# Two graph layers over one adjacency matrix: a row's tiles in three runs by kind

### What is the reference?

```python
# x: (8192, 128), adj: (8192, 8192), both float32
neigh = adj @ x
x = layernorm(x + x @ W_self.T + neigh @ W_neigh.T + b)              # layer 0
A_t = adj + eye;  D = A_t.sum(axis=1);  D_inv = where(D > 0, D ** -0.5, 0)
HW = x @ W.T + b
x = layernorm(x + relu(D_inv[:, None] * A_t * D_inv[None, :] @ HW))  # layer 1
```

### Which lines change?

In rows 4 to 15 the row's list was: eight F tiles, then D, L and (while there are any) F in turn. It becomes: all F tiles, then all D tiles, then all L tiles. The F, D and L tiles of a row number 12, 4 and 4 in rows 4 to 7; 8, 8 and 8 in rows 8 to 11; 4, 12 and 12 in rows 12 to 15. The row's last F or D tile, which the end-of-row work counts from, is now the last D, with all L tiles of the row behind it. The steps at which GpSimd loads the spilled blocks back are written by the stores of L sums that they wait for.

```diff
@@ row_steps
-    mixed = fresh[:8]
-    for n, step in enumerate(double):
-        mixed += [step, late[n]] + fresh[8 + n:9 + n]
-    return mixed + fresh[8 + len(double):]
+    return fresh + double + late
@@ gpsimd block
             held_by = {col: t for t, col in held}
+            stored = GROUPS[len(GROUPS) - NB // SB][-1]
             full = {SB * u + SB - 1: len(GROUPS) - NB // SB + 2 + u for u in range(NB // SB - 1)}
...
                 for at, col in held:
-                    if t == max(at + 2, END0[NB - 2] + 9) and col < NB - 1:
+                    if t == max(at + 2, stored + 4) and col < NB - 1:
                         x1_back_in(at, col)
...
-                if t == END0[NB - 1] + 4:
+                if t == GROUPS[-1][-1] + 5:
                     low_back_in(END0[NB - 1], NB - 1, len(GROUPS), s_lowlast)
```

### What does the profiler show before the change?

How to read it: one execution, slowest core, us unless ns; L and a number is a source line. 1 busy time by engine, 2 the same in 40 slices (tenths; PEclk the granted TensorE clock), 3 DMA queues, 4 the chain that set the end, 5 groups by cost and what they waited for, 6 DMA issues and landing times.

```text
span 1486.5 us, 16469 instructions
## 1 busy us (share of the span) xinstructions
PE 1458.8 (98%) x6498; PEld 1196.4 (80%) x6498; DVE 1074.6 (72%) x906; ACT 879.9 (59%) x621; POOL 270.1 (18%) x269
## 2 busy tenths in 40 slices
PE   7999999999999999999999999999999999999996
PEld 6877778888888888888888888888888888777875
DVE  5888887778686758567585756756755755789997
ACT  5667665656565546455464544544544544677886
POOL 0013111202020202020020200200200231344554
PEclk9999999999999999999999999999999999999999
DMA  9999999889998978789797888887887899998995
GB/s 361 337 363 365 368 376 345 331 326 338 325 348 302 347 273 324 284 269 337 272 343 263 299 276 265 298 289 262 295 287 262 292 390 339 343 352 330 382 356 193
DMA packets 73629, 472.16 MB, mean 318 GB/s; under 512 B 8928, under 2 KB 9568, under 8 KB 20304
## 3 DMA queue, kind: packets, MB, share of 16 engines
q1 hardware_dynamic: 62880, 440.76, 80.4%
q0 software_dynamic: 10672, 30.35, 6.4%
HBM read 452.99 MB, written 17.83 MB: 317 GB/s over the span
## 4 chain that ended last, share of the span: by engine, by line
PE 85%; DVE 5%; DMA 5%; ACT 2%; issue 2%; POOL 0%; SPq 0%; ACTq 0%; DVEq 0%
PE acc L586 30%; PE acc L592 15%; PE own L586 13%; PE late L586 12%; PE own L592 7%; PE late L592 6%; DMA raw<-tiles 4%; DVE a_lo L344 4%; ACT a_hi L221 2%; PE acc L600 1%; PE late L622 1%; DVE stats L350 1%; DMA out<-h 1%; PE late L579 0%; DMA x<-x_t 0%
## 5 line engine op out<-in xcount | busy, mean ns | idle before, releaser
L344 DVE TENSOR_TENSOR a_lo<-raw,a_hi 128x2048 fp32r<-128x2048 f32 x416 | 950.0, 2289 | 381.3 <-ACT a_hi L221 378.4
L221 ACT ACTIVATE a_hi<-raw 128x2048 fp32r<-128x2048 f32 x416 | 797.8, 1918 | 578.0 <-PE own L586 245.2
L586 PE MATMUL acc<-a_hi,z_lo 128*128 128x512 f32 x1024 | 405.8, 396 | 2.6 <-ACT a_hi L221 2.6
L586 PE MATMUL acc<-a_hi,z_hi 128*128 128x512 f32 x1024 | 399.6, 390 | 0.0
L592 PE MATMUL acc<-a_lo,z_hi 128*128 128x512 f32 x1024 | 277.1, 392 | 1.4 <-DVE a_lo L344 1.2
L592 PEld LDWEIGHTS acc<-a_lo,z_hi 128*128 128x128 f32 x1024 | 191.2, 188 | 47.4 <-DVE a_lo L344 8.1
L586 PEld LDWEIGHTS acc<-a_hi,z_lo 128*128 128x128 f32 x1024 | 192.5, 188 | 45.4 <-issue 4.8
L586 PEld LDWEIGHTS acc<-a_hi,z_hi 128*128 128x128 f32 x1024 | 192.6, 188 | 41.1 <-issue 1.9
L586 PE MATMUL own<-a_hi,g_lo 128*128 128x512 f32 x464 | 181.0, 390 | 0.0
L586 PE MATMUL own<-a_hi,g_hi 128*128 128x512 f32 x464 | 180.6, 389 | 0.0
L586 PE MATMUL late<-a_hi,g_lo 128*128 128x512 f32 x384 | 152.8, 398 | 0.0
(11 more groups left out here) (104 smaller groups left out, 823.5 us busy)
## 6 DMA issues: line engine op xcount, KB each, us to landing
raw<-tiles SPq DMA_DIRECT2D x416, 1024.0 KB, 6.2
low_spill<-raw POOLq DMA_DIRECT2D x24, 256.0 KB, 6.1
wide<-x_t POOLq DMA_DIRECT2D x16, 256.0 KB, 6.4
x_spill<-x POOLq DMA_DIRECT2D x16, 256.0 KB, 6.3
z_lo<-low_spill POOLq DMA_DIRECT2D x16, 256.0 KB, 8.0
z_hi<-x_spill POOLq DMA_DIRECT2D x15, 256.0 KB, 6.3
low_spill<-low_own POOLq DMA_DIRECT2D x12, 256.0 KB, 5.9
out<-h POOLq DMA_DIRECT2D x5, 256.0 KB, 6.8
```

The source lines that it names most:

```text
L221: nc.scalar.activation(a_hi[:, t % 2, :, :], raw[:, n * TILE:(n + 1) * TILE].rearrange("p (c m) -> p c m", c=KC), ACT.Copy).then_inc(s_hi, 1)
L344: nc.vector.tensor_tensor(a_lo[:, t % 2, :, :], raw[:, n * TILE:(n + 1) * TILE].rearrange("p (c m) -> p c m", c=KC), a_hi[:, t % 2, :, :]. ...
L586: done = nc.tensor.matmul(bank[:, :], part[:, c, :], a_hi[:, t % 2, c, :], start=first and c == 0 and part is lo, stop=False)
```

### What were the times without the change?

| | before |
|---|---|
| median of 3 runs (lowest to highest) | 1489.99 us (1488.79 to 1495.3) |
| profiled execution: its time / its span | 1488.27 us / 1486.5 us |
| TensorE (PE) busy | 1458.8 us, 98% |
| VectorE (DVE) busy | 1074.6 us, 72% |
| ScalarE (ACT) busy | 879.9 us, 59% |
| `a_lo` on VectorE, 416 times | 2289 ns each |
| `a_hi` on ScalarE, 416 times | 1918 ns each |
| HBM traffic | 452.99 MB read, 17.83 MB written, 317 GB/s over the span |
| mean granted TensorE clock | 0.995 of full speed |

### What was expected?

The prediction took TensorE to bound the kernel where the change acts. From 1490 us it added 4 us for eight rows and took off 3 us at the end: 1491 us, with a range of 1480 to 1510 us.

### What happened to the run time?

Slower: a run takes 1.5% more time than it did.

| | before | after |
|---|---|---|
| median (lowest to highest) | 1492.64 us (1488.79 to 1496.88), 4 runs | 1516.53 us (1510.57 to 1520.87), 4 runs |
| ratio, 95% interval | | 1.0154, 1.0119 to 1.0189 |
| profiled execution: time / span | 1488.27 / 1486.5 us | 1514.78 / 1512.9 us |
| TensorE busy | 1458.8 us, 98% | 1471.3 us, 97% |
| ScalarE's `a_hi` waits for a tile's load | 49.1 us, 48 times | 119.3 us, 105 times |

A forecast was written before the change was run, and what follows sets the result against it.

The forecast's parts named there:

- The limit in the middle: Rows 4 to 15: TensorE's matmul chain sets the pace, 2.72 us per single tile, so the middle has nothing to gain.
- The deficit: Runs of 16 single tiles: DMA needs 49.8 us, TensorE 43.5 plus some 2 us, so 4 to 5 us short.
- The reserve: Four loaded buffers hold about 8 to 11 us and hide most; 0 to 1 us lost in each of eight rows.
- The chain of sums: Copies for sums of rows above come every 10.9 us, each waiting for the store before; fits with 3 us to spare.
- The gain at the end: Row 15's block finishes twelve tiles before the last stage, its reloads fall into the double run: 3 us back.
- The rival cause: Raised with the experiments: end-of-row work and L sum copies, crowded into single-tile runs, delay `a_hi` and `a_lo`; no chance given.

### Why was the prediction wrong?

The main cause of the measured outcome is DMA supply: in the runs of 16 single tiles (F and L tiles, with 12 matmuls each) the sixteen DMA engines are the limit, and what the four buffers held did not cover the deficit. With only half of each tile loaded, the changed order took 1478.8 us and the old order 1476.6 us, 2.2 us apart in place of 23.9.

**The limit in the middle.** The prediction said that TensorE sets the pace at 2.72 us for a single tile, that the middle of the kernel has nothing to gain, and that the order moves only the demand on the DMA, which had to carry 385 GB/s in a run of single tiles and had shown 369 at a share of 0.96. That was the right place to look, but TensorE kept its pace only at the start of a run: in the run from row 14 into row 15, 16 steps took 50.6 us, 3.16 us each. The changed kernel's trace has 1.01 of DMA share and 372 GB/s over 44 us of this run. The Trainium skill, "DMA: Bandwidth & Descriptors", section "Specifications", gives the fabric's ceiling as 435 GB/s. The trace agrees, with 427 GB/s as the best of the stretches of 6 us in that run (1184 to 1190).

**The deficit.** The prediction put it at 4 to 5 us a run, by bytes at one rate: 49.8 us of DMA work against some 45.5 us of TensorE. That size held for the rows with the most side transfers, although the parts were different. In rows 12 to 15: 16 tiles at 2.77 us (77.0% of 1512.9 us for 440.76 MB, the bytes of 420 tiles) are 44.3 us, three accumulating stores 4.8 us and three other small transfers 2.1 us, together 51 us as an estimate, against 46.5 us that the same 16 steps took with half loads: 4.5 us. An accumulating store costs more than its bytes: 1.4 to 1.6 us of all engines for 0.26 MB, where another small transfer costs 0.70 us. That these stores count was shown: cut to 2 KB each, they gave back 11 to 13.5 us of the 24 in the changed order and nothing in the old one. The Trainium skill, "DMA: Bandwidth & Descriptors", section "Rules for kernel authors", says that an accumulate reads its destination and writes it later. The trace agrees in so far as these stores take about twice the engine time of plain transfers of their size; no run here shows which part of it is the read.

**The reserve: the step that failed.** The prediction let four loaded buffers hide 8 to 11 us, and so lost only 0 to 1 us a row. Next to nothing was hidden: by the sum above the engines needed 51 us for 16 steps, TensorE with half loads needed 46.5, and the steps took 50.6 us. Between 1148.8 and 1204.4 us ScalarE began 17 tiles and the queue of tile loads moved 17.01 MB, 16.2 tiles: the stock fell by less than one tile, 0.8 x 2.77 = 2.2 us of DMA work, and against it the engines idled 18% of the first 11 us, 2.0 us. One cause is seen at the start of the run: the buffers are full, and a load can begin only when VectorE gives one back. The other is that a buffer is no reserve while ScalarE and VectorE read it, 1.92 and 2.29 us. Four buffers in turn at 2.72 us come round in 10.9 us, so a load has at most 6.7 us to land before ScalarE waits. Loads landed in 4.8 us (median, 1000 to 1050 us) in the mixed order before the change and in 7.9 us in this run. So the DMA could fall behind by some 2 us and not by 8 to 11. This is an estimate from the traces and was not tested by a run with another number of buffers. It fits the end state: with 18 loads issued in 55.6 us and 7.9 us to land, some 2.6 of them are under way at once, partly landed, and the stock is never empty.

So rows 12 to 15 lost 14.7 us (0.5, 3.7, 5.7 and 4.9 us row by row), rows 8 to 11 lost 8.0 us and rows 4 to 7 lost 4.1 us, of which 1.4 us each in the last two come from the marks that divide the trace (6 matmuls more in the stretch). The forecast was 4 us for eight rows, with nothing for the other four of the twelve.

**The chain of sums.** The prediction gave the copies 3 us to spare over the store before them. They never waited: VectorE shows no wait for a store of sums. The spare was smaller, since these stores now land in 8.4 us (median) where they took 6.1: with 0.9 us to issue, 9.3 of the 10.9 us between copies.

**The gain at the end.** The prediction gave 3 us back because the reloads of row 15 would fall into the run of D tiles and not into the last stage. This step failed too. Three reloads were issued after the start of the last stage in the old order and three in the changed one: some wait for the sums of row 15's L tiles, and these are the row's last tiles now. What moved is the store of the row's own block, from 4 us behind the start of the stage to 32 us ahead of it. Nothing came back: the stage took 199.7 us for 197.9, and VectorE's wait for an output store is 5.3 us where it was 5.7, as the prediction said of this wait. (The store itself takes 8.2 us, but VectorE waits for only part of it.) A difference of 2 us in this stage is within what its DMA varies by: the old order with the short accumulating stores also took 199.7 us there.

**The rival cause.** End-of-row work and copies crowded into the run of single tiles cost little: 2.4 us in rows 12 to 15 with half loads, and nothing in rows 4 to 11 beyond the 6 matmuls that the marks add to each stretch. How much they add when the DMA is full, by giving buffers back later, was not separated.

**The length and the side transfers.** With D and L tiles in turn by fours the kernel took 1494.05 us, ratio 1.0026, and rows 12 to 15, with at most 8 single tiles in a row, took 440.8 us against 441.4 before and 456.1 after the change. Length alone does not set the loss: runs of 16 lost 0.2 to 2.1 us in rows 4 to 7, which have no accumulating store, and 3.0 to 4.1 us in rows 12 to 15, which have three each (whole loads against half ones). The order by fours changes both, the length and how closely these stores follow each other.

The range missed for the same reason: its upper end, 1510 us, leaves 20 us of loss over 1490, 2.5 us for each of eight rows, and the loss was spread over twelve rows, with 14.7 us in the last four.

### What carries over to other kernels?

Where two kinds of steps differ in how many bytes they need for the same compute time, their order is a means to level the demand. Put the light and the heavy ones in short turns, no longer than the prefetch covers, even if the sums over the whole kernel stay the same. Do not count the prefetch as the number of buffers. Count it as what it can be drawn down by, seen in a trace as tiles begun less tiles loaded (here less than 1 of 4 buffers): the time for all buffers to come round, less the time that a buffer is being read, less the time that a load takes to land. Price side transfers by their share of engine time, not by bytes. Compare the new demand with the busy share of the DMA in the stretch that will be made longer, not with the share over the whole kernel (84 to 87% here).

### What did the runs show of the hardware?

An accumulating store from GpSimd of 0.26 MB took 1.4 to 1.6 us of all sixteen DMA engines and a plain small transfer on the same queue 0.70 us. A tile of 1.05 MB took 2.77 us after the change, and by the same sum 2.84 us before it (80.4% of 1486.5 us for 440.76 MB).

Stretches that wait for DMA varied from run to run here, and those that wait for TensorE did not. The order before with half loads ran in 1475.9 to 1477.0 us over 4 runs; the order with D and L tiles in turn by fours in 1486.45 to 1501.44 us over 10. In the profiled runs rows 4 to 7 with the same order took 270.8 and 272.1 us, and rows 0 to 3, which no variant with whole loads changes, between 205.9 and 210.9 us. Rows 12 to 15 in the order before, where ScalarE waits for a load once (1.1 us), took 441.4 us in the kernel before, 441.4 us with half loads and 441.3 us with short accumulating stores.
